# A post-LN decoder layer on one core: loads and queries ahead of cross-attention's first scores, and routing's choice in four parts

## The edit

In stage B's lead, SyncE waits for the third value matmul of sequence 0 and issues the load of context 2 before the stores of the last quad's queries; the body of sequence 0 no longer issues it. TensorE computes the last quad's queries before the first two score matmuls and no longer after them. TensorE's wait for the routing constants is moved from the start of stage B to the routing count. `choose` is cut into four parts, spread over the steps of sequences 10 and 14 and the first step of the next; `compare` and the exponentials stand one step earlier. No instruction of computation is added or dropped.

In the diff, the body of `choose` without its parts (the old lines, same operations in the same order) is cut.

```diff
--- before.py
+++ after.py
@@ -372,7 +372,7 @@
         dve.tensor_tensor(self.e[:, 0:n], lg, top.unsqueeze(2).to_broadcast([STEPS, n, EXPERTS]), ALU.subtract
                           ).then_inc(self.less_top, 1)
 
-    def choose(self, dve, i):
+    def choose(self, dve, i, parts=range(4)):
 
 
         lo, hi = BATCHES[i]
@@ -390,23 +390,27 @@
             self.link(dve, dve.tensor_reduce(self.hot[:, 0:n, k], work, AX_X, ALU.max))
             self.link(dve, dve.tensor_tensor(self.mask[:, 0:n, k], rev, over_e(self.hot[:, 0:n, k]), ALU.is_equal))
 
...
+        if 0 in parts:
+            dve.wait_ge(self.exp_done, i + 1)
+            self.link(dve, dve.tensor_reduce(gate[:, :, 0], e, AX_X, ALU.max))
+            self.link(dve, dve.tensor_tensor(work, e, over_e(gate[:, :, 0]), ALU.is_equal))
+            first_hot(0)
+        if 1 in parts:
+            self.link(dve, dve.tensor_scalar(work, self.mask[:, 0:n, 0], -3.0e38, None, ALU.mult))
+            self.link(dve, dve.tensor_tensor(lg, work, lg, ALU.add))
+            self.link(dve, dve.tensor_reduce(top, lg, AX_X, ALU.max))
+            self.link(dve, dve.tensor_tensor(work, lg, over_e(top), ALU.is_equal))
+        if 2 in parts:
+            first_hot(1)
+            dve.sem_inc(self.masked, 1)
+        if 3 in parts:
+            self.link(dve, dve.tensor_reduce(total, e, AX_X, ALU.add))
+            self.link(dve, dve.tensor_tensor(work, self.mask[:, 0:n, 1], e, ALU.mult))
+            self.link(dve, dve.tensor_reduce(gate[:, :, 1], work, AX_X, ALU.add))
+            self.link(dve, dve.tensor_scalar(total, total, 1e-9, None, ALU.mult))
+            self.link(dve, dve.tensor_tensor(denom, gate[:, :, 0], gate[:, :, 1], ALU.add))
+            self.link(dve, dve.tensor_tensor(denom, denom, total, ALU.add))
+            dve.reciprocal(self.inv[:, 0:n], denom).then_inc(self.inv_ready, 1)
 
     def exponentials(self, act, i):
         n = BATCHES[i][1] - BATCHES[i][0]
@@ -419,6 +423,7 @@
         n = BATCHES[i][1] - BATCHES[i][0]
         flat = self.mask[:, 0:n].rearrange("p s k e -> p (s k e)")
         w = 2 * EXPERTS
+        pe.wait_ge(self.consts, 10)
         pe.wait_ge(self.masked, i + 1)
         pe.matmul(out[0:STEPS, 0:n * w], self.tri[:], flat, start=True, stop=False)
         for s in range(n - 1):
@@ -1371,12 +1376,14 @@
                         store_k(seq, s, name, o, 0)
                     if s == 0:
                         load_k(s, STORES)
+                sp.wait_ge(misc_full, seq.use("V2")[0] + 1)
+                load_contexts(sp, dram, shared, ctx_loaded, 2, 0)
                 end.store_q(sp, QUADS - 1)
                 sp.wait_ge(q_stored, Q_STORES * QUADS)
 
             def body(seq, s):
 
-                if seq.makes(2):
+                if seq.makes(2) and not first(seq):
                     sp.wait_ge(misc_full, Seq(seq.it, seq.s - 1).use("V2")[0] + 1)
                     load_contexts(sp, dram, shared, ctx_loaded, seq.count(1, 2), s)
                 if seq.makes(1):
@@ -1483,7 +1490,7 @@
                 for j in range(SPS):
                     if j == 2 and before:
                         deviation(seq)
-                    if j == 2 and batch_at(seq, 0) is not None:
+                    if j == 1 and batch_at(seq, 0) is not None:
                         route.exponentials(act, batch_at(seq, 0))
                     exps(seq, s, j, j or before)
                     if j == 0 and before:
@@ -1621,12 +1628,14 @@
                     mask_and_max(seq, j, 2)
                     mask_and_max(seq, j, 3)
                     finish_step(seq, j, before)
+                    if j == 0 and batch_at(seq, 0) is not None:
+                        Seq(seq.it, seq.s - 1).wait_freed(dve, "lg")
+                        route.compare(dve, batch_at(seq, 0))
                     if j == 1 and before:
                         normalise_o(seq)
                         i = batch_at(seq, 0)
                         if i is not None:
-                            Seq(seq.it, seq.s - 1).wait_freed(dve, "lg")
-                            route.compare(dve, i)
+                            route.choose(dve, i, (0,))
                         i = batch_at(seq, 1)
                         if i is not None:
                             n = BATCHES[i][1] - BATCHES[i][0]
@@ -1636,6 +1645,8 @@
                                         misc_free[seq.use("pos")[1]])
                     if j == 2 and before:
                         normalise(seq)
+                    if j == 2 and batch_at(seq, 0) is not None:
+                        route.choose(dve, batch_at(seq, 0), (1,))
                     if j == 3:
                         if seq.makes(1):
                             copy_v(seq, 1 - s, 1)
@@ -1643,7 +1654,9 @@
                         if before:
                             copy_x2T(seq)
                         if batch_at(seq, 0) is not None:
-                            route.choose(dve, batch_at(seq, 0))
+                            route.choose(dve, batch_at(seq, 0), (2,))
+                    if j == 0 and batch_at(seq, 1) is not None:
+                        route.choose(dve, batch_at(seq, 1), (3,))
 
             def tail(seq):
                 for n in range(2):
@@ -1660,7 +1673,6 @@
         def _(pe):
             pe.wait_ge(w_loaded, 16 * NUM_WB)
             pe.wait_ge(consts, 3)
-            pe.wait_ge(route.consts, 10)
 
             def acquire(seq, name):
                 _, i, before = seq.use(name)
@@ -1776,8 +1788,8 @@
                 for o in range(DC):
                     keys(seq, 1, "next ", o, 16)
                 last("x1T")
+                last("q")
                 first_scores(seq, 0)
-                last("q")
                 for o in range(DC):
                     uses.wait_freed(pe, ("q", QUADS - 1, o))
```

More of the change, by code:

```diff
@@ L391, in first_hot @@
             self.link(dve, dve.tensor_tensor(self.mask[:, 0:n, k], rev, over_e(self.hot[:, 0:n, k]), ALU.is_equal))
[L393 to L406, removed]
@@ L407, in choose @@
-        self.link(dve, dve.tensor_tensor(denom, gate[:, :, 0], gate[:, :, 1], ALU.add))
-        self.link(dve, dve.tensor_tensor(denom, denom, total, ALU.add))
-        dve.reciprocal(self.inv[:, 0:n], denom).then_inc(self.inv_ready, 1)
+        if 0 in parts:
[3 more added lines that the diff above has]
+            first_hot(0)
```

## The program it belongs to

```python
x = layernorm(x + mamba(x))                 # selective scan; x is (16, 100, 256)
# cross-attention of each sequence to its context of 361 tokens, 16 heads of depth 16
q, k, v = x @ wq + bq, ctx @ wk + bk, ctx @ wv + bv
logits = q_h @ k_h.T / 4 + mask * -1e9
x = layernorm(x + (softmax(logits) @ v_h) @ wo + bo)
# mixture of 8 experts, top 2 by the router
logits = x @ Wg
gates = softmax(logits)
idx1 = argmax(gates);  idx2 = argmax(logits without idx1)
w1, w2 = gate1 / (gate1 + gate2 + 1e-9), gate2 / (gate1 + gate2 + 1e-9)
pos1 = running count of idx1;  pos2 = running count of idx2 + all of idx1
x = layernorm(x + w1 * expert[idx1](x) + w2 * expert[idx2](x))
```

## The kernel as it stood

| | before |
|---|---|
| median of three runs | 1173.77 us (1172.4, 1173.77, 1182.21) |
| the profiled execution's own time | 1187.18 us |
| its span | 1185.5 us |
| PE, DVE, ACT, POOL busy | 81%, 65%, 46%, 45% |
| mean granted clock of TensorE | 0.895 |
| stage B | from 481 us to about 890 us |

### Profiler output for the unedited kernel

How to read it: one execution, slowest core, us unless ns; L and a number is a source line. 1 busy time by engine, 2 the same in 40 slices (tenths; PEclk the granted TensorE clock), 3 DMA queues, 4 the chain that set the end, 5 groups by cost and what they waited for, 6 DMA issues and landing times. The chain is left out here.

```text
span 1185.5 us, 19051 instructions
## 1 busy us (share of the span) xinstructions
PE 961.0 (81%) x5744; PEld 660.1 (56%) x5745; DVE 765.5 (65%) x1632; ACT 546.8 (46%) x1402; POOL 530.7 (45%) x346
## 2 busy tenths in 40 slices
PE   6577768787876777669999898898772999999994
PEld 2233334343433433436666666666552999999982
DVE  4497989897999789438778878788854222222224
ACT  3457434753575264226655656456530223333224
POOL 0568887889789898100000000044044244433322
PEclk9699888998998988969879989799965999999997
DMA  3800353243206401356656656557716011111106
GB/s 102 285 14 4 111 208 98 65 176 136 84 13 222 121 0 56 120 202 212 217 161 189 227 170 212 196 163 226 257 29 213 23 38 42 36 36 36 36 27 171
DMA packets 96545, 146.21 MB, mean 123 GB/s; under 512 B 29092, under 2 KB 85816, under 8 KB 94312
## 3 DMA queue, kind: packets, MB, share of 16 engines
q1 hardware_dynamic: 85696, 131.81, 34.4%
q0 software_dynamic: 3584, 7.51, 1.9%
q10 hardware_dynamic: 7208, 6.21, 1.8%
HBM read 94.81 MB, written 50.69 MB: 123 GB/s over the span
## 5 line engine op out<-in xcount | busy, mean ns | idle before, releaser
L1105 PE MATMUL y_ps<-hb,ident 128*128 128x400 f32 x512 | 224.8, 577 | 111.1 <-POOL hb L729 101.2
L721 POOL TENSOR_TENSOR hb<-w,Bs 128x1600 f32<-128x1600 f32 x64 | 229.9, 3593 | 45.3 <-DVE w L1001 40.9
L1105 PEld LDWEIGHTS y_ps<-hb,ident 128*128 128x128 f32 x512 | 102.3, 213 | 220.2 <-POOL hb L729 137.8
L847 ACT ACTIVATE dA<-w,decay 128x400 f32<-128x400 f32 x256 | 141.9, 587 | 157.9 <-DVE hb L977 109.9
L1461 ACT ACTIVATE w<-w,nmx 100x361 f32<-100x361 f32 x256 | 150.7, 590 | 114.8 <-DVE nmx L1550 114.8
L729 POOL TENSOR_TENSOR hb<-hb,Cs 128x800 f32<-128x800 f32 x64 | 127.1, 1985 | 62.5 <-DVE hb L969 62.2
L1537 DVE CUSTOM_DVE_ANT_0 w<-s_ps,early 100x361 f32<-100x361 f32 x256 | 126.3, 530 | 42.2 <-PE s_ps L1692 38.4
L2046 ACT ACTIVATE hT<-hT_ps,b1c 128x128 f32<-128x128 f32 x256 | 69.7, 383 | 176.1 <-PE hT_ps L2204 176.1
L1416 POOL COPY early<-inv 100x256 f32<-100x256 f32 x16 | 6.4, 400 | 304.4 <-DVE inv L1558 304.4
L2204 PEld LDWEIGHTS hT_ps<-xTt,early 128*128 128x128 f32 x1024 | 122.0, 196 | 3.5 <-issue 1.9
L2204 PE MATMUL hT_ps<-xTt,early 128*128 128x128 f32 x1024 | 122.5, 279 | 1.3 <-DVE xTt L2120 1.3
(11 more groups left out here) (289 smaller groups left out, 1372.4 us busy)
## 6 DMA issues: line engine op xcount, KB each, us to landing
k_rows<-k_sb SPq DMA_DIRECT2D x128, 181.0 KB
k<-k_rows SPq DMA_DIRECT2D x16, 1448.0 KB, 6.5
Bs<-bc_rows SPq DMA_DIRECT2D x16, 800.0 KB, 4.8
Cs<-bc_rows SPq DMA_DIRECT2D x16, 800.0 KB, 7.0
w<-in_L_ffn_W SPq DMA_DIRECT2D x16, 512.0 KB
xe<-zeros SPq DMA_DIRECT2D x8, 935.2 KB
q<-q_rows SPq DMA_DIRECT2D x16, 400.0 KB, 6.1
early<-in_ctxT SPq DMA_DIRECT2D x16, 361.0 KB, 5.3
```

What stands on the lines that cost most here:

```text
L721: pool.tensor_tensor(hb[:, V % HB_RING:V % HB_RING + 2], du[:, q % 2, half(gp)].unsqueeze(1).to_broadcast(shape), Bs[:, n:n + 2].unsqueeze ...
L847: ins = act.activation(dA[V % 2][:, i * QT:(i + 1) * QT], delta[:, q % 2, g], ACT.Exp, scale=decay[:, g, n:n + 1])
L1105: ins = pe.matmul(y_ps[i][:, 0:QT], ident[:], hb[:, V % HB_RING, i], start=False, stop=(n == STATES - 1))
```

## Expected

TensorE was taken to bound stage B, standing still in four places. From 1173.8 us, 12 us for the entry and 11 us for routing were taken off, giving 1151 us, range 1142 to 1162 us.

## Timing with the edit

Faster: a run takes 0.93% less time than it did.

| | before | changed |
|---|---|---|
| median | 1179.16 us (20 runs, 1172.09 to 1188.0) | 1168.66 us (20 runs, 1159.97 to 1176.62) |
| ratio to before | | 0.9907, 95% interval 0.9883 to 0.9931 |
| the profiled execution's own time, span | 1187.18, 1185.5 us | 1163.45, 1161.8 us |
| mean granted clock in it | 0.895 | 0.910 |
| PE, DVE, ACT, POOL busy | 81%, 65%, 46%, 45% | 82%, 66%, 47%, 46% |

A forecast was written before the change was run, and what follows sets the result against it.

The forecast's parts named there:

- The routing constants: Entry of stage B: TensorE's first key matmul waited for GpSimd's last routing constant; moving the wait starts it 1.2 us sooner.
- Context 2 and the queries in the idle time: Entry: queries fill TensorE's 4.7 us idle time and context 2 arrives in time, ending a 7.64 us wait.
- The new bound: Entry: second sequence's key load, behind the query stores in SyncE's order, comes 6 us earlier; TensorE waits 1 to 2 us.
- the strongest way to the other side: Entry: query stores pile up, second key load lands no sooner, TensorE stalls at half clock, choice parts stall it; about 1177 us.
- Routing: Choice of both batches, cut into parts: 7.7 us of stalls plus 8 of slow clock, less 4, so about 11 us gained.
- eight parts of 0.5 us: Routing: the allowance taken back for the choice's parts of about 1 us on VectorE, 4 us in the sum.
- The base: Starting time of the forecast's sum for the whole kernel, 1173.8 us.

## Review

### Why the gain was half of the forecast

Places are counted here from T, the start of TensorE's projection of the last quad, and a mark is the place in each sequence where TensorE spreads the inverse sums (mark 2 in sequence 2).

**The main cause.** The stage's entry is bound by a chain of transfers on SyncE's queue, and the change shortened TensorE's waits in it but hardly the chain. At the keys made from context 2 the changed kernel was 12.3 us ahead of the kernel before; at mark 2 it was 2.4 us ahead. The kernel before reached mark 2 at 76.0 us, the changed one at 73.6 and 73.9 us in two profiles, one with the second key load put ahead of the query stores at 73.8 us, and only one with the query stores taken out of the entry at 66.4 us. So the query stores, with SyncE's wait for them to land, were what held the entry up to mark 2. Whether their transfer time or SyncE's waiting in program order weighs more was not separated: the run took away both, and it had the second key load first as well. The kernel without the query stores there took 1159.29 us where the changed kernel took 1169.83 us on the same chip (ratios to before 0.9833 and 0.989, with intervals that overlap a little). But part of its lead is lost again one sequence later, behind the moved stores: from mark 3 on it was 3.0 us ahead.

**The routing constants, forecast 1.2 us: right.** TensorE's first wait fell from 3.49 to 2.30 us.

**Context 2 and the queries in the idle time, forecast 12.3 of the 13.5 us: the sum is right, in part by luck.** At the keys made from context 2 the changed kernel is 12.3 us ahead, not counting the 1.2 us. The two waits named in the forecast, 4.72 and 7.64 us, gave 9.5 us of it. They did not go whole: 0.96 us are left at the first scores, and 1.90 us at context 2, whose load was issued at 496.97 us and served among the stores, so that it took 9.7 us to land. Another 2.5 us the forecast did not have: the queries' matmuls, no longer behind an idle wait, ran at a granted clock of 1.00 in place of 0.54 and took 2.92 us in place of 5.37 us. The queries won nothing at the first scores, which wait for the first key load before and after, 17.7 us behind T; their worth is that they no longer stand behind these scores.

**The new bound, forecast as a key load 6 us earlier and 1 to 2 us of waiting: this is the step that failed.** The prediction said that the query stores can begin about 6 us sooner, right behind the key stores, and "that puts the load 6 us earlier". They were issued 5.6 us sooner. But both sets of stores move at 173 to 198 GB/s; at 183 GB/s their 3.05 MB take 16.7 us. Before the change the DMA engines had paused for not quite 2 us between the two sets: that, and not 6 us, was there to win, and the load of context 2 used part of it. The key load was issued 0.8 us earlier against T. TensorE waited 3.63 us (5.29 us with the entry's changes alone), its clock fell to 1.2 GHz behind that, and sequence 1, which had taken 20.2 us, took 24.0 us. In sequence 2, where the clock had fallen before and now did not, 2.7 us came back, so that mark 3 is 5.1 us ahead. With the entry's changes alone the kernel gained 5 us (ratio 0.9957, interval 1 to 9 us), not 12. "Issued sooner" had been taken for "landed sooner"; the strongest way to the other side in the prediction named this very pile-up, as the unlikely case.

That the clock follows is in "TensorE: Matmul & The Clock Gate" of the Trainium skill, in the part "HAM oscillation" (HAM is its name for the monitor that sets the clock): a wait for a DMA between stretches of matmuls can put the array back to its cold clock, so that the next stretch starts cold. The trace agrees: after the 3.63 us wait the granted clock is 0.50 for 12 us with TensorE busy for 11.26 of them.

**Routing, forecast 11 us (7.7 us of stalls and 8 us of slow clock, less 4 us, which is 11.7 and had been rounded down); measured 7 us (ratio 0.9941, interval 3 to 11 us) with routing's change alone.** The stalls of 4.18 and 3.52 us fell to 0.37 and 0.24 us, as forecast. What is given back for it was sized too low. It was set at eight parts of 0.5 us; but over the four sequences around the two choices TensorE's idle time fell by only 2.6 us in the changed kernel, so that 5.1 of the 7.7 us stayed or came back as idle time. Most of it is not at the parts but at the placing in the next sequence, one block of VectorE of 3.2 us for the first batch, which came to stall TensorE 1.78 and 1.88 us. The clock fell behind both stalls, and in the first batch's own sequence behind an idle time of 0.56 us among the parts. Thus the faster clock gave 5.9 us and not 8, and only 1.6 us of it at the first batch. The two together make 8.5 us in that one execution; the runs bear out 3 to 11 us. Cutting the placing in two took the first batch's stall to 0.59 us and its sequence from 26.2 to 23.9 us; for the second batch it delayed GpSimd's sending, which held TensorE up 4.84 us, so that the kernel gained nothing (ratio 0.9927).

**The base.** The sum began at 1173.8 us, the median of three runs; twenty gave 1179.16 us. The forecast of 1151 us lay 17.7 us below the measured 1168.66 us; 5.4 us of that are the base, and 12 us the gain that did not come.

### What to carry to other kernels

When a wait on a transfer is taken away, list what stands behind it in the same queue and work out when each lands from bytes and the rate that the trace shows for that kind of transfer; issuing sooner helps only if the engines were free. Follow the lead past the first sequence: here 12 us won at one point were 2.4 us one sequence later, because the next key load still came at its old time. And work that hides behind a slow stretch becomes visible once the stretch is fast: look at what the same engine does in the next step before the gain is counted.

### What the runs showed that was not expected

- The stores by which keys and queries change partitions keep the 16 DMA engines half busy at 173 to 198 GB/s, while the loads of the same data run at 330 to 450 GB/s with a share of about 0.9.
- The same stage A, with not one instruction changed, brought the last quad's first projection at places from 476.92 to 485.99 us in eight profiled executions; at most 1.2 us of these 9 come from the moved wait. Over the 29 runs of the kernel before on one chip the mean granted clock went from 0.885 (1188.7 us) to 0.907 (1174.3 us), with lower times, on the whole, at a higher clock; single pairs of profiles can't size a change of 1%.
- In the loop over sequences the clock also falls behind an idle time of 0.56 us, in sequence 10 of all six profiled executions with the choice in parts (four key matmuls at 2.77 in place of 1.48 us), and stays up behind one of the same length in sequence 11 of the kernel with the placing in two (1.48 us). The length of the idle time alone does not decide it. A sequence in which the clock falls takes 22.5 to 23.7 us in place of 20.4 to 21.0 us.
